# One flat input tensor, reciprocals widened on GpSimd, and another order of keys, values and evictions in a transformer block

### What is the reference?

```python
def adaln(x, t, w, b):
    scale, shift = jnp.split(t @ w + b, 2, axis=-1)
    return layernorm(x) * (1.0 + scale) + shift

def block(x, t, ctx):                        # x is already layer-normed
    h1 = adaln(x, t, norm1_w, norm1_b)
    x = mha(h1, h1, wq, wk, wv, wo, bo) + x  # softmax(q k^T / 8) v, 512 keys
    h2 = adaln(x, t, norm2_w, norm2_b)
    x = mha(h2, ctx, ...) + x                # 32 keys
    h3 = adaln(x, t, norm3_w, norm3_b)
    return glu_ff(h3, ...) + x

x = x + block(layernorm(x), cond, ctx)
x = x + expert_ff_and_norm(layernorm(x))
```

### What was edited?

All inputs but one (`spread`) lie in one flat device tensor per core, each load a contiguous block of it. Thirteen instead of eight matmuls run before the first modulation. K0 to K3 are made one after the other, then the scores of pairs 0 and 1, then V0 to V3; V3 and Q1 change place in the first group of four, and VectorE's and ScalarE's reads are put in another order. The scores of a pair wait only for Khi, and for Klo ahead of their third part. VectorE takes the reciprocals of 128x4 sums, and GpSimd copies them out to 128x256 (`widened`). ScalarE copies V7 ahead of two exponentials. The third modulation is made after the cross-attention scores.

```diff
-WARM = {"inputs": 8, ...}
+WARM = {"inputs": 13, ...}
-UNITS = [("Q", 0), ("K", 0), ("K", 1), ("K", 2), ("K", 3), ("V", 0), ("V", 1), ("V", 2),
-         ("K", 4), ("V", 3), ("K", 5), ("Q", 1),
+UNITS = [("Q", 0), ("K", 0), ("K", 1), ("K", 2), ("K", 3), ("V", 0), ("V", 1), ("V", 2), ("V", 3),
+         ("K", 4), ("Q", 1), ("K", 5),
-BETWEEN_TURNS = {1: [("K", 4), ("V", 3), ("K", 5), ("Q", 1)],
+BETWEEN_TURNS = {1: [("K", 4), ("Q", 1), ("K", 5), None],
...
+        def piece(name):
+            first = P * sum(BLOCKS[k] for k in list(BLOCKS)[:list(BLOCKS).index(name)])
+            return a["all"][first:first + P * BLOCKS[name]].rearrange("(p f) -> p f", p=P)
...
-            sp.dma_start(early[:, :], a["early"]).then_inc(early_in, 16)
+            sp.dma_start(early[:, :], piece("early")).then_inc(early_in, 16)
-                sp.dma_start(wq[:, j], a["wq"][:, j]).then_inc(wq_in[j], 16)
+                sp.dma_start(wq[:, j], piece(f"wq{j}")).then_inc(wq_in[j], 16)
...
 # GpSimd
+            for g in range(GROUPS):
+                pool.wait_ge(inverted, g + 1)
+                if g > 0:
+                    pool.wait_ge(spread_done, g)
+                nc.gpsimd.tensor_copy(rsum[:, :, :], inverse[:, 4 * g:4 * g + 4].to_broadcast([P, 4, DH])).then_inc(widened, 1)
 # ScalarE
             high_unit(("K", 0))
+            high_unit(("K", 1))
             high_weights(wv_in[0], wvhi, wv, wv_hi, 0)
-            high_unit(("K", 1))
             high_unit(("K", 2))
+            high_unit(("K", 3))
             exp(0, 0)
-            high_unit(("K", 3))
+            high_unit(("V", 0))
             exp(0, 1)
-            high_unit(("V", 0))
...
                 read_turned(lead - 2, 1)
+                if g == 1:
+                    high_unit(units[1])
                 read_turned(other - 2, 0)
...
                 read_turned(other - 2, 1)
+                if g == 3:
+                    high_unit(units[3])
                 exp(lead, 1)
                 exp(other, 0)
-                if g != 2:
-                    high_unit(units[3])
                 exp(other, 1)
 # VectorE
-                nc.vector.reciprocal(rsum[:, slots, :], psumr[:, 4 * g:4 * g + 4].to_broadcast([P, 4, DH])).then_inc(summed, 1)
+                nc.vector.reciprocal(inverse[:, four], psumr[:, four]).then_inc(inverted, 1)
...
-            read_unit(("K", 2))
             row_max(0, 0)
             row_max(0, 1)
-            read_unit(("K", 3))
+            read_unit(("K", 2))
             row_max(1, 0)
             row_max(1, 1)
-            read_unit(("V", 1))
+            read_unit(("K", 3))
             for g in range(1, GROUPS):
                 row_max(lead, 0)
                 invert_sums(g - 1)
+                if g == 1:
+                    read_unit(("V", 1))
                 row_max(lead, 1)
+                if g == 1:
+                    read_unit(("V", 3))
                 row_max(other, 0)
...
 # TensorE
-                pe.wait_ge(*was_read(("K", p)))
+                pe.wait_ge(unit_hi, splits_before(("K", p)))
...
+                    if k == 2:
+                        pe.wait_ge(*was_read(("K", p)))
...
-            do_unit(("K", 2))
-            scores(0)
-            do_unit(("K", 3))
-            scores(1)
-            for i in range(3):
+            for p in (2, 3):
+                do_unit(("K", p))
+            for p in (0, 1):
+                scores(p)
+            for i in range(4):
                 do_unit(("V", i))
...
-            for k in (1, 2):
-                modulation(k).then_inc(mod_ps, 1)
+            modulation(1).then_inc(mod_ps, 1)
...
+            modulation(2).then_inc(mod_ps, 1)      # after the cross-attention scores
```

More of the change, by code:

```diff
@@ L32 @@
 Y_EARLY = 4
-WARM = {"inputs": 8, "first norm": 2, "h1": 3, "queries": 3, "h2": 3, "softmax": 3, "third norm": 6, "expert's norm": 6}
+WARM = {"inputs": 13, "first norm": 2, "h1": 3, "queries": 3, "h2": 3, "softmax": 3, "third norm": 6, "expert's norm": 6}
 R_COND, R_NORM, R_FB1, R_EB1 = 0, 1, 7, 15
@@ L78, in two_tiles @@
     return slice(2 * k * P, 2 * (k + 1) * P)
+BLOCKS = {"x0": 2 * D, "x1": 2 * D, "early": COLS + 2 * D, "wq0": HALF, "wk0": HALF, "wv0": HALF, "wq1": HALF, "wk1": HALF,
+          "wv1": HALF, "context": CTX + 2 * INNER, "cross": INNER + 4 * D, "outs": 2 * PAIRS * D, "fw1": 2 * DFF, "ffn": 3 * DFF}
 def block_program(nc, a, out):
     with ExitStack() as ctx:
+        def piece(name):
+            first = P * sum(BLOCKS[k] for k in list(BLOCKS)[:list(BLOCKS).index(name)])
+            return a["all"][first:first + P * BLOCKS[name]].rearrange("(p f) -> p f", p=P)
         def sb(name, *shape, dt=F32):
@@ L126, in block_program @@
         prob, PT = sb("prob", P, 8, S), sb("PT", P, 4, QT, P)
-        negmax, psumr, rsum = sb("negmax", P, H), sb("psumr", P, H), sb("rsum", P, 8, DH)
+        negmax, psumr, inverse = sb("negmax", P, H), sb("psumr", P, H), sb("inverse", P, H)
+        rsum = sb("rsum", P, 4, DH)
         OT = sb("OT", P, PAIRS, P)
@@ L151, in block_program @@
         u_ps = ctx.enter_context(nc.psum_tensor("u_ps", [P, S], F32))
-        unit_bank = {unit: (u_ps, o_ps)[k % 2] for units in BETWEEN_TURNS.values() for k, unit in enumerate(units)}
+        unit_bank = {unit: (u_ps, o_ps)[k % 2] for units in BETWEEN_TURNS.values() for k, unit in enumerate(units) if unit}
         unit_bank.update({("Q", 0): u_ps, ("K", 0): t_ps[1], ("K", 1): o_ps, ("K", 2): t_ps[0], ("K", 3): t_ps[1],
-                          ("V", 0): u_ps, ("V", 1): o_ps, ("V", 2): t_ps[0]})
+                          ("V", 0): u_ps, ("V", 1): o_ps, ("V", 2): t_ps[0], ("V", 3): t_ps[1]})
         mod_bank = [o_ps, o_ps, o_ps]
@@ L183, in block_program @@
         unit_done, unit_hi, unit_read, unit_read_act = sem("unit_done"), sem("unit_hi"), sem("unit_read"), sem("unit_read_act")
-        scored, maxed, exped, summed, spread_done, spread_read = (sem(v) for v in ("scored", "maxed", "exped", "summed", "spread_done", "spread_read"))
+        scored, maxed, exped, inverted, widened, spread_done, spread_read = (sem(v) for v in ("scored", "maxed", "exped", "inverted", "widened", "spread_done", "spread_read"))
         p_turned, p_read, p_read_dve, pv_done, o_read, y_done = (
@@ L242, in _ @@
         def _(sp):
-            sp.dma_start(x[:, 0:2, :], a["x"][:, 0:2, :]).then_inc(x_in[0], 16)
-            sp.dma_start(x[:, 2:QT, :], a["x"][:, 2:QT, :]).then_inc(x_in[1], 16)
-            sp.dma_start(early[:, :], a["early"]).then_inc(early_in, 16)
+            for k in range(2):
+                sp.dma_start(x[:, 2 * k:2 * k + 2, :].rearrange("p t d -> p (t d)"), piece(f"x{k}")).then_inc(x_in[k], 16)
+            sp.dma_start(early[:, :], piece("early")).then_inc(early_in, 16)
             for j in range(2):
-                sp.dma_start(wq[:, j], a["wq"][:, j]).then_inc(wq_in[j], 16)
[L248 to L251, removed]
+                sp.dma_start(wq[:, j], piece(f"wq{j}")).then_inc(wq_in[j], 16)
+                sp.dma_start(wk[:, j], piece(f"wk{j}")).then_inc(wk_in[j], 16)
+                sp.dma_start(wv[:, j], piece(f"wv{j}")).then_inc(wv_in[j], 16)
+            sp.dma_start(context[:, :], piece("context")).then_inc(context_in, 16)
+            sp.dma_start(cross[:, :], piece("cross")).then_inc(cross_in, 16)
             sp.dma_start(spread[:, :, :].rearrange("p v d -> p (v d)"), a["spread"].to_broadcast([P, 6 * D])).then_inc(spread_in, 16)
-            sp.dma_start(outs[:, :, :, :], a["outs"]).then_inc(outs_in, 16)
-            sp.dma_start(fw1[:, :], a["fw1"]).then_inc(fw1_in, 16)
-            sp.dma_start(ffn[:, :], a["ffn"]).then_inc(ffn_in, 16)
+            sp.dma_start(outs[:, :, :, :].rearrange("p w c d -> p (w c d)"), piece("outs")).then_inc(outs_in, 16)
+            sp.dma_start(fw1[:, :], piece("fw1")).then_inc(fw1_in, 16)
+            sp.dma_start(ffn[:, :], piece("ffn")).then_inc(ffn_in, 16)
             sp.wait_ge(res_done, 1)
@@ L501, in invert_sums @@
             def invert_sums(g):
-                slots = slice(4 * (g % 2), 4 * (g % 2) + 4)
+                four = slice(4 * g, 4 * g + 4)
                 dve.wait_ge(exped, 4 * g + 4)
-                if g >= 2:
-                    dve.wait_ge(pv_done, 2 * g - 2)
-                nc.vector.reciprocal(rsum[:, slots, :], psumr[:, 4 * g:4 * g + 4].to_broadcast([P, 4, DH])).then_inc(summed, 1)
+                nc.vector.reciprocal(inverse[:, four], psumr[:, four]).then_inc(inverted, 1)
             def read_sums(g):
@@ L564, in _ @@
                 read_unit(units[2])
-                if g < 3:
+                if g == 2:
                     read_unit(units[3])
@@ L574, in _ @@
             read_o(PAIRS - 1)
-            for k in (1, 2):
-                dve.wait_ge(mod_ps, k + 1)
-                modulation(k)
+            dve.wait_ge(mod_ps, 2)
+            modulation(1)
             dve.wait_ge(y_done, 1)
@@ L603, in _ @@
```

(25 more changed lines are left out.)

### Where does the old version spend its time?

The page is one execution under the profiler, slowest core; times in us unless marked ns, Lnnn a source line. Parts: engine busy times, 40 slices in busy tenths (PEclk is TensorE's granted clock), DMA queues, the critical chain, the costliest instruction groups (busy, mean ns, idle before and its releaser), DMA issues.

```text
span 79.4 us, 1373 instructions; the slowest of 8 cores (76.4 to 79.4 us)
## 1 busy us (share of the span) xinstructions
PE 68.5 (86%) x489; PEld 50.0 (63%) x489; DVE 49.9 (63%) x121; ACT 35.3 (44%) x79; POOL 15.2 (19%) x28
## 2 busy tenths in 40 slices
PE   6969998997999889799999389999999597896910
PEld 2245764574788768578557188999867283782900
DVE  0564555969998269994799801953665926356360
ACT  6102549299669909477453940500031580330300
POOL 3060084999700000000000000000020302005020
PEclk9999999999999999999999965999999999999999
DMA  0898899969989100000000000000000000000001
GB/s 24 183 203 232 269 311 321 317 156 205 309 348 392 53 4 0 0 8 4 0 0 0 0 0 0 8 0 0 0 0 0 0 0 0 0 8 0 0 0 33
DMA packets 2310, 6.73 MB, mean 85 GB/s; under 512 B 256, under 2 KB 768, under 8 KB 2048
## 3 DMA queue, kind: packets, MB, share of 16 engines
q1 hardware_dynamic: 2304, 6.65, 28.7%
HBM read 6.58 MB, written 0.07 MB: 84 GB/s over the span
## 4 chain that ended last, share of the span: by engine, by line
PE 53%; DVE 16%; ACT 11%; issue 7%; DMA 4%; POOL 3%; SPq 1%; POOLq 1%; ACTq 0%
PE t_ps L777 7%; PE t_ps L754 6%; ACT prob L344 6%; PE s_ps L730 4%; DMA early<-in_early 4%; DVE negmax L499 4%; PE s_ps L656 4%; DVE Klo L476 3%; PE u_ps L677 3%; PE s_ps L788 3%; ACT Khi L335 3%; PE s_ps L777 2%; PE o_ps L661 2%; PE s_ps L855 2%; DVE rsum L507 2%
## 5 line engine op out<-in xcount | busy, mean ns | idle before, releaser
L344 ACT ACTIVATE prob<-s_ps,negmax 128x512 f32<-128x512 f32 x16 | 11.0, 697 | 5.1 <-DVE negmax L499 5.1
L271 POOL TENSOR_TENSOR rstd<-veps,half 128x1 f32<-128x1 f32 (+1 forms) x6 | 3.6, 603 | 49.8 <-DVE veps L430 49.7
L656 PE MATMUL s_ps<-const-bfloat16-1.0 128*128 128x512 bf16 x31 | 10.7, 483 | 0.8 <-PEq L954 0.8
L499 DVE TENSOR_REDUCE negmax<-s_ps 128x1 f32<-128x512 f32 x16 | 10.3, 673 | 1.3 <-PE s_ps L730 1.3
L352 ACT COPY PT<-t_ps 128x512 f32<-128x512 f32 x13 | 7.6, 587 | 4.4 <-PE t_ps L754 4.4
L777 PE MATMUL t_ps<-PT,V 128*64 128x128 f32 x96 | 7.4, 320 | 1.6 <-ACT V L333 1.6
L754 PE MATMUL t_ps<-ident,prob 128*128 128x128 f32 x56 | 8.5, 276 | 0.0
L777 PEld LDWEIGHTS t_ps<-PT,V 128*64 128x64 f32 x96 | 6.6, 162 | 2.5 <-issue 2.0
L754 PEld LDWEIGHTS t_ps<-ident,prob 128*128 128x128 f32 x56 | 6.5, 141 | 2.5 <-issue 1.9
L507 DVE RECIPROCAL rsum<-psumr 128x256 f32<-128x256 f32 x4 | 7.0, 1743 | 0.0
L656 PEld LDWEIGHTS s_ps<-const-bfloat16-1.0 128*128 128x128 bf16 x31 | 3.5, 121 | 4.1 <-issue 2.9
(11 more groups left out here) (193 smaller groups left out, 140.3 us busy)
## 6 DMA issues: line engine op xcount, KB each, us to landing
context<-in_context SPq DMA_DIRECT2D x1, 1040.0 KB, 10.8
outs<-in_outs SPq DMA_DIRECT2D x1, 1024.0 KB, 17.4
cross<-in_cross SPq DMA_DIRECT2D x1, 768.0 KB, 13.0
ffn<-in_ffn SPq DMA_DIRECT2D x1, 768.0 KB, 19.8
wq<-in_wq SPq DMA_DIRECT2D x2, 256.0 KB, 5.0
wk<-in_wk SPq DMA_DIRECT2D x2, 256.0 KB, 6.3
wv<-in_wv SPq DMA_DIRECT2D x2, 256.0 KB, 6.6
fw<-in_fw SPq DMA_DIRECT2D x1, 512.0 KB, 18.6
```

The lines of the kernel that those rows point to most:

```text
L271: nc.gpsimd.tensor_tensor(rstd[:, slot:slot + count], veps[:, slot:slot + count], half[:, 0:count], ALU.pow).then_inc(rstd_done, 1)
L344: nc.scalar.activation(prob[:, head % 8, :], s_ps[bank], ACT.Exp, bias=negmax[:, head:head + 1], accum_out=psumr[:, head:head + 1]).then_i ...
L499: nc.vector.tensor_reduce(negmax[:, head:head + 1], s_ps[2 * (p % 2) + h], AX_X, ALU.max, negate=True).then_inc(maxed, 1)
L656: mm(bank[:, :], ones[:, 0:P], ones, start=True, stop=True)
```

### What were the times without the change?

| what | value |
|---|---|
| median of 3 runs | 81.26 us (81.25 to 81.71) |
| profiled execution | 81.22 us, of which the slowest core's span is 79.4 us |
| spans of cores 0 to 7 | 79.4, 77.8, 77.8, 76.8, 77.9, 76.4, 78.2, 78.0 us |
| busy on core 0 | TensorE 86%, VectorE 63%, ScalarE 44%, GpSimd 19% |
| VectorE reciprocal 128x256 (L507) | 4, of 1743 ns each |
| VectorE row maximum 128x512 (L499) | 16, of 673 ns each |
| VectorE copy V (L482), 128x512 | 5, of 681 ns each |
| both later modulations (L661), in the chain that ended last | 0.79 us from 51.54 |
| loads, issue to landing | x 2.2 us, early 3.4, wq 5.0, wk 6.3, wv 6.6 (medians) |
| core 6: longest wait in its first 9.5 us, for wq | 1.86 us, its query matmul at 9.45 |

### Did it help?

Faster: a run takes 4.8% less time than it did.

The changed kernel takes 77.34 us (median of 4 runs, 77.21 to 77.42), the kernel before 81.25 us (4 runs, 81.22 to 81.71): ratio 0.9518, 95% interval 0.9494 to 0.9541. The prediction was 78.1 us. In the profiled execution (77.31 us) the spans of cores 0 to 7 are 74.2, 74.6, 74.7, 75.5, 74.4, 74.3, 74.4 and 74.4 us: the slowest lost 3.9 us, and the cores now lie within 1.3 us of each other where they lay 3.0 apart.

A forecast was written before the change was run, and what follows sets the result against it. TensorE's clock, then the loads, bound the start; afterwards TensorE is nearly full and only its waits can be won. 81.26 - 1.0 - 1.2 - 0.5 - 0.4 - 0.4 - 0.2 + 0.5 = 78.1 us, range 76.6 to 79.7.

The forecast's parts named there:

- Thirteen warm-ups: Before the first modulation: TensorE runs without a gap, core 0's keys start near 9.4 us; 1.0 us gained in the sum.
- Core 6 gains nothing and becomes the core to beat: At the start: core 6 (78.2 us), already fast, waits for wq, so the slowest core gives 1.2 us at most.
- V7 early, 1.2 us: V7 copied ahead of two exponentials starts about 1.1 us sooner; of TensorE's 1.6 us wait, 1.2 counted as gained.
- The reciprocals, 0.4 us through one wait: The wait behind Klo goes with three of the 1.74 us reciprocals: 0.4 us gained.
- hidden under TensorE: The reciprocals' time other than the wait behind Klo was taken as already covered by TensorE's work, gaining nothing.
- Rows of keys 0.2: Splitting the wait of the scores, together with rows of keys, was to give about 0.2 us.
- Q1 0.5: Q1 made two places earlier was to take away a wait of 0.5 us.
- V3 0.5 charged: V3 now needs K3 and V3 read by VectorE behind row maxima: a loss of 0.5 us.
- One modulation off the chain, 0.4: One modulation taken off the chain saves half of 0.79 us: 0.4 us.
- The flat tensor, nothing: Loads from one tensor move the same bytes in rows of the same length: 0 us.
- The way to end slower: Slow cores' clock stays low through thirteen warm-ups, pushing everything back 1.3 us; V3 and later exponentials eat the gain: 83.1 us.

### Why was the prediction right, and where it was not?

The forecast was 78.1 us, faster, in a range of 76.6 to 79.7; measured were 77.34. Direction and range hold. The main cause of the outcome is TensorE's clock: the kernel before let it fall, or did not let it rise, in two gaps, one ahead of the first modulation and one ahead of the third group's product with V, and the change all but closes the first and halves the second. The two parts that do so, put alone into the kernel before (13 instead of 8 warm-up matmuls, and the copy of V7 ahead of two exponentials), gave 78.42 us against 81.25 to 81.55 for the kernel before, so 2.8 to 3.1 of 3.9 us; 0.8 us of that is the shorter wait itself. The other 1.1 us are, by stages, 1.0 from the smaller reciprocals and 0.5 from one modulation, less 0.4 for the new order of units.

Between the slowest cores of the two profiled executions (79.4 and 75.5 us) the 3.9 us are, by the starts of TensorE's groups and the runs with single parts: keys start 0.5 sooner (10.30 to 9.80), V7's wait 0.8, the product behind it 1.5, reciprocals 1.0, modulation 0.5, the new order -0.4. The forecast had 1.0, 1.2, nothing, 0.4, 0.4 and +0.2 for these, 3.2 in sum. That it came so near is in part luck: the two terms that were too large stood against two that were left out or too small.

- **Thirteen warm-ups: right mechanism, wrong size.** I had said that TensorE then runs without a gap until `early` lands, worked out 0.9 us for core 0 and put 1.0 into the sum. With eight put back, the changed kernel took 79.3 us, where it had taken 77.34, and 77.24 beside it with a tensor for each load: about 2 us. I read two slow cores of one execution, with keys at 10.3 and 10.5 us. Other executions with eight start keys as late as 12.03, and the metric takes the worst of eight cores. The thirteen warm-ups took from 4.30 to 5.71 us on the eight cores of one execution, and on the last of them the clock had not risen at their end. The Trainium skill, page "TensorE: Matmul & The Clock Gate", section "What's actually happening", says that the clock's monitor does not restart with the kernel, so the moment of the rise varies; the traces agree.
- **"Core 6 gains nothing and becomes the core to beat": this step failed.** On core 6 TensorE had waited 1.9 us for wq and ScalarE 2.6 for wk, and keys started at 10.63. In the changed kernel no core waits for either and core 6 starts at 8.75. Why the loads came in time stays open; what the runs show of it stands under the flat tensor below. By the forecast's own figures core 0 would have stayed the slowest (79.4 - 0.9 = 78.5 against 78.2). And core 0 was not the slowest through its start: cores 1, 4 and 6 started keys later than it (10.48, 10.38 and 10.63 against 10.30) and ended 1.2 to 1.6 us sooner. The difference is its slow product with V.
- **V7 early, 1.2 us: the term was too large, and a larger one beside it was missed.** The wait shrank by 0.8 (from 1.6 to 0.77). The copy had started about 0.8 us after V7 was made and cannot start before it; 0.59 us of copy stay in the wait. Missed was the product behind it: 3.4 to 3.6 us at 1.2 GHz on three of eight cores, 1.9 on the rest. Matmuls of constants put into the unchanged wait left it at 1.9 on all eight. The 3.5 us and the dip of the clock row at that place were in the trace and the page of before; I read only the wait.
- **The reciprocals, 0.4 us through one wait: the wait was right, "hidden under TensorE" failed.** The wait behind Klo in the second group is gone, 0.4. On a core whose clock stayed up the third group loses another 0.6 to the 128x256 reciprocals, and in the new order the first group loses 1.5 more (17.8 against 16.3 us). With the lower clock behind that longer wait on two cores, the changed kernel with the old reciprocals took 80.69 us, a cost of 3.3 us. The Trainium skill, page "VectorE: DVE Perf Modes", section "First, the fixed hardware budget", has the reciprocal as a divide that is iterated; its time fits that, with 1743 ns against 418 for a copy of 128x256, and 0.17 us for 128x4.
- **Rows of keys 0.2 and Q1 0.5 gained, V3 0.5 charged: wrong in sum.** That is 0.2 us gained; measured are 0.4 lost. From the first keys to the first product it is 1.0 us longer (15.3 to 16.3), for V3 is made sooner but waits 0.8 for K3's low part and is then read 0.7 too late; from that product to the next scores it is 0.6 shorter (2.5 to 1.9), which is the wait for Qlo.
- **One modulation off the chain, 0.4: right.** It stood at 0.79 for two in the chain and stands at 0.34 for one; the last stage is 0.5 shorter.
- **The flat tensor, nothing: right, as far as the runs show.** With a tensor for each load the kernel took 77.24 us. But "rows of the same length" left out that the rows of a half of wk, 2048 bytes each, began 4096 bytes apart and now lie one behind the other. With the old layout 11 of 32 profiled cores waited for wk, by 0.2 to 2.6 us; with the new one none of 32. No run changed the layout alone, so this is a strong association and its worth is open; in the run with the old layout and thirteen warm-ups the two cores that waited did not set the time.
- **The way to end slower** that I gave, warm-ups that stay at the lower clock, does happen, on core 3 of the changed kernel's profile. It makes that core the slowest, by 0.8 us over the next, not by 1.3 on all.

### What carries over to other kernels?

Where the metric is the slowest of several cores, look at every core's timeline at each long gap of TensorE (here 1.6 us and more): the price is not only the gap but also the work behind it at half the clock, on whichever cores are hit, so shortening the gap can pay more than its length. Price a slow operation by what stands behind it in its engine's queue in the new order, not in the old one: moving V3 forward would have cost 1.5 us more, had the reciprocal not been made small in the same change.

### What did the hardware show that was not expected?

- The same program and the same 1.6 us wait lowered the clock on 3 of 8 cores and not on 5; a wait of 2.2 us did on 2 of 8. Behind the wait of 0.8 us no core's product with V slowed, in the 8 cores of the changed kernel and the 40 of the five other profiled runs that have it.
- In the first microseconds the column of the granted clock reads 1.00 (core 0 of the kernel before, 0.76 to 4.40 us) while matmuls of 128x512 stand 0.43 us apart, as they do at 1.2 GHz; 0.22 apart is 2.4. There the level has to be read from the matmuls.
- A clock can fall after the work has come back: behind 1.88 us without matmuls at the start, in the run with V7 moved alone, the modulation still took 0.58 us, and the slow matmuls began about 1.1 us after the gap's end. A second core of that run did the same behind 1.56 us, and one of the run with the filled wait behind 1.63 us.
